# The y sums of a seven-product convolution on GpSimd: four sums of two blocks become eight sums of one

## The chip, the cores and the metric

The kernel runs on one core of a Trainium2 chip. The metric is the device time of one execution in microseconds, as the median of several executions. All times below are in microseconds unless marked ns.

## The reference

Sixteen images x of 1024 channels and 32 x 32 pixels go through three projections to 512 channels, a nonlocal coupling, a projection back and a group norm over the whole image, with the input added:

```python
t = einsum('oc,bchw->bohw', Wt, x)
p = einsum('oc,bchw->bohw', Wp, x)
g = einsum('oc,bchw->bohw', Wg, x)
# three Taylor terms of t and p, with constants alpha:
att = einsum('bkn,bn->bk', p_taylor, gf)      # three numbers for an image
y   = einsum('bk,bkn->bn', att, t_taylor)     # att0*a0 + att1*a1*t + att2*a2*t**2
z   = einsum('oc,bchw->bohw', Wz, y)
out = (z - mean(z)) * rsqrt(var(z) + 1e-5) * gn_w + gn_b + x
```

## The kernel before, in words

**Two phases.** The first phase (to about 1300 us) computes p and g of all images and sums up att. The second phase takes the images b = 0 to 15 once more: it computes t, from it w = t * (c2 * t + c1), which is y without its constant, then z = Wz y, the statistics of z, and the output. All matrix products are made from operands split in two parts, x = hi + lo, in three matmuls: hi*hi, hi*lo, lo*hi (L355 to L357). ScalarE casts the hi part (x_hi L611, y_hi L651), the vector engine (DVE) subtracts it from the raw values for the lo part (x_lo L907, y_lo L922).

**z in seven products.** y and Wz are cut into 2 x 2 blocks and multiplied in seven products instead of eight (`z_stage`, stages j = 0 to 6), for which sums of the y blocks are needed. A y block is 128 x 2 x 512: two column blocks, k = 0 and 1, `KZ` = 2 of them. `y_raw` holds Y11 and Y21 (doubled over even and odd images), Y12, Y22 and YT. GpSimd (POOL) forms, in `y_sums` (from L1220), four sums in place (L1218): Y11 = Y12 - Y11 for stage 4, YT = Y22 - Y11 for stage 1, Y12 = Y22 - Y12 for stage 3, and, after stage 1 has its y_lo, YT = Y21 - YT for stage 5. Stages 0, 2 and 6 take Y11, Y21 and Y22 as they are. Between the sums of two images GpSimd computes the channel factors of the image before (`channel_factors`, L1172 to L1180). In the last image GpSimd also makes the y_lo of stages 4 to 6 (L1253).

**Order of the work.** Every engine has its own program, written out by hand, in order, with semaphores between the engines. TensorE's body of image b: `t_group(b, 1)`, the projection of the second half of the pixels; in it, after its third and fifth x chunk, two tiny matmuls for the statistics of image b-1 (`stat_means` L400, which waits for the vector engine's aggregate L966, and `stat_squares` L405); `z_stage(b, 0)`; `t_group(b + 1, 0)`, the projection of the first half of the next image; then `z_stage(b, 1)` to `z_stage(b, 6)`. The last image has no next one, and its stages come in the order 0, 2, 1, 3, 4, 5, 6. A `t_group` reads the eight chunks of x in four pairs q = 0 to 3, and waits for the x_lo of each pair.

Alongside `t_group(b + 1, 0)` the other engines do the following, each in this order. ScalarE: the u of the second half (`t_to_u`, L628); x_hi of pair 1; copies of stage 0 (L661); x_hi of pair 2; finishing of row 4 of image b-1 (`finish`, L671, which waits for the vector engine's scaling, L1006) and its store; y_hi of stage 1; x_hi of pair 3; y_hi of stage 2; finishing of rows 5 to 7. The vector engine: the products w (`u_to_w`, L915); x_lo of pair 1; x_lo of pair 2; scaling of row 4 (L1006); y_lo of stage 1; x_lo of pair 3; y_lo of stage 2; scaling of rows 5 to 7; the products w of image b+1's first half; then the reads of z (L946), the y_lo of the later stages and the statistics (L957, L966). GpSimd: the four y sums of image b.

**Semaphores around the sums.** `w_ready` counts the products w (four for each half of an image, two column blocks of Y12 or Y11 first, then two of Y22 or Y21), `y_lo_ready` the y_lo blocks, `y_summed` the sums, four for an image. A y_hi of stage 1, 3, 4 or 5 waits in `y_split` (L643) for the count of its sum, with the same threshold for both blocks.

Of the kernel before, what the change touches and what calls it, by code (L numbers as in the profile page):

```python
# [17 lines left out]
SET = 4  # L18
# [9 lines left out]
STAGES = 7  # L28
# [7 lines left out]
KZ = KY // 2  # L36
# [5 lines left out]
def z_order(b):  # L42

    return (0, 2, 1, 3, 4, 5, 6) if isinstance(b, int) and b == NB - 1 else tuple(range(STAGES))
# [16 lines left out]
ALU = mybir.AluOpType  # L61
# [4 lines left out]
def rbf_nonlocal_block(nc, x, wt_t, wpg_t, wz, wz_t, gn_w, gn_b, out):  # L66
# [16 lines left out]
    with ctx:  # L83
# [3 lines left out]
        def sem(name):  # L87
            return ctx.enter_context(nc.semaphore(name))
# [38 lines left out]
        Y11, Y21 = [y_raw[:, 0:2, :], y_raw[:, 4:6, :]], [y_raw[:, 2:4, :], y_raw[:, 6:8, :]]  # L127
        Y12, Y22, YT = (y_raw[:, i:i + 2, :] for i in (8, 10, 12))
# [69 lines left out]
        w_ready = sem("w_ready")  # L198
        y_hi_ready = sem("y_hi_ready")
        y_lo_ready = sem("y_lo_ready")  # L200
        y_summed = sem("y_summed")
# [304 lines left out]
        def _(act):  # L506
# [124 lines left out]
            def y_from(j, odd):  # L631
                return (Y11[odd], YT, Y21[odd], Y12, Y11[odd], YT, Y22)[j]

            def y_split(b, j, odd):

                at = z_order(b).index(j)
                for k in range(KZ):
                    if j in (0, 2):
                        act.wait_ge(w_ready, SET * 2 * b + j + k + 1)
                    elif j == 6:  # L640
                        act.wait_ge(w_ready, SET * (2 * b + 2))
                    else:
                        act.wait_ge(y_summed, 4 * b + {1: 2, 3: 3, 4: 1, 5: 4}[j])  # L643
                    if k == 0:

                        if isinstance(b, int) and STAGES * b + at < 2:
                            act.wait_ge(prod_done, SET * STAGES * NB)
                        else:
                            act.wait_ge(z_done, SET * (STAGES * b + at - 1))
                    slot = 2 * ((at + odd) % 2) + k  # L650
                    nc.scalar.copy(y_hi[:, slot, :], y_from(j, odd)[:, k, :]).then_inc(y_hi_ready, 1)  # L651
# [57 lines left out]
            split_x(0, 1, 1)  # L709
            t_to_u(0, 0, 0)  # L710
            y_split(0, 0, 0)

            def body(b, odd, last=False):
# [18 lines left out]
                if last:  # L732
                    y_split(b, 2, odd)
                    copy_z1(b, odd)
                    y_split(b, 1, odd)
                    finish(b - 1, 4, 5)
                    y_split(b, 3, odd)
                    finish(b - 1, 5, MZ)
                else:
                    split_x(b + 1, 0, 1)  # L740
                    copy_z1(b, odd)
                    split_x(b + 1, 0, 2)
                    if not first:
                        finish(b - 1, 4, 5)
                    y_split(b, 1, odd)
                    split_x(b + 1, 0, 3)
                    y_split(b, 2, odd)
                    if not first:
                        finish(b - 1, 5, MZ)
                    t_to_u(b + 1, 0, 1 - odd)  # L750
# [408 lines left out]
        def _(pool):  # L1159
# [26 lines left out]
            def b_sums(b):  # L1186

                for c in range(2):
                    if isinstance(b, int) and c == 0:
                        pool.wait_ge(b12_early, 16)  # L1190
                    else:
                        pool.wait_ge(b_landed[R12], 16 * b + 16)
                    pool.wait_ge(b_lo_ready, KB * STAGES * b + 2 * c + 2)
                    b_sum(R11, R12, R11, c, ALU.subtract)
                    if isinstance(b, int) and c == 0:
                        pool.wait_ge(b22_early, 16)
                    else:
                        pool.wait_ge(b_landed[R22], 16 * b + 16)
                    pool.wait_ge(b_summed, 8 * b + 2 * c + 1)
                    b_sum(RT, R22, R11, c, ALU.subtract)  # L1200
                if isinstance(b, int):
                    for c in (0, 2):
                        pool.wait_ge(a_summed, c + 1)
                        nc.gpsimd.tensor_tensor(a21_raw[:, c:c + 2, :], a11_raw[:, c:c + 2, :],
                                                a21_raw[:, c:c + 2, :], ALU.subtract).then_inc(s3_ready, 1)
                for c in range(2):
                    pool.wait_ge(b_summed, 8 * b + 4)
                    b_sum(R12, R22, R12, c, ALU.subtract)
                for c in range(2):
                    pool.wait_ge(b_landed[R21], 16 * b + 16)  # L1210
                    pool.wait_ge(b_lo_ready, KB * (STAGES * b + 1) + 2 * c + 2)
                    b_sum(RT, R21, RT, c, ALU.subtract)

            b_sums(0)
            with pool.Fori(1, NB) as b:
                b_sums(b)
            def y_sum(dst, in0, in1):
                nc.gpsimd.tensor_tensor(dst, in0, in1, ALU.subtract).then_inc(y_summed, 1)  # L1218

            def y_sums(b, odd):  # L1220

                pool.wait_ge(w_ready, SET * (2 * b + 1) + 2)
                pool.wait_ge(y_lo_ready, KZ * STAGES * b + KZ)
                y_sum(Y11[odd], Y12, Y11[odd])
                pool.wait_ge(w_ready, SET * (2 * b + 2))
                pool.wait_ge(y_summed, 4 * b + 1)
                y_sum(YT, Y22, Y11[odd])
                pool.wait_ge(y_summed, 4 * b + 2)
                y_sum(Y12, Y22, Y12)
                pool.wait_ge(y_lo_ready, KZ * (STAGES * b + z_order(b).index(1) + 1))  # L1230
                y_sum(YT, Y21[odd], YT)

            y_sums(0, 0)
            pool.wait_ge(consts_ready, 1)
            pool.wait_ge(gn_landed, 32)
            channel_factors(0)
            y_sums(1, 1)
            with pool.Fori(1, NB // 2 - 1) as c:
                channel_factors(2 * c - 1)
                y_sums(2 * c, 0)  # L1240
                channel_factors(2 * c)
                y_sums(2 * c + 1, 1)
# [44 lines left out]
```

## Time and profile before

| | |
|---|---|
| median of 3 runs | 2655.45 (2654.43 to 2655.7) |
| the profiled execution | 2652.6 |
| its span, first to last instruction | 2650.8 |
| mean granted TensorE clock, share of full speed | 0.993 |
| TensorE busy | 2551.4 |
| vector engine busy | 1961.9 |
| ScalarE busy | 875.2 |
| GpSimd busy, 274 instructions | 553.6 |

The span is counted from the first to the last instruction in the profile, the execution's own time is 1.8 more. The profiled execution is 2.85 shorter than the median of the runs. Busy times of different engines overlap, so they don't add up to the span; a wait is idle time of an engine, named with the instruction that ended it. In rows, PE is TensorE, DVE the vector engine, ACT ScalarE and POOL GpSimd, and L stands for a line of the kernel.

### The profile page before, as it was taken

The numbers are of one execution on the slowest core, as the hardware profiler recorded it, in microseconds if no ns is written. First come the engines' busy times: TensorE is split into PE (matmuls) and PEld (weight loads), VectorE is DVE, ScalarE is ACT, GpSimd is POOL, SyncE is SP. The second block draws the span as 40 slices with busy tenths as digits, with TensorE's granted clock in tenths as the row PEclk, the third lists the DMA queues.
The fourth block names the chain that finished last, engine by engine and source line by source line (L and its number), as shares of the span: only waits on it lengthen the run. The fifth ranks groups of instructions, "written<-read, shape, count | busy, mean of one in ns | idle before, by whom it ended". The sixth has DMA issues, their size and how long they took to land.

```text
span 2650.8 us, 33913 instructions
## 1 busy us (share of the span) xinstructions
PE 2551.4 (96%) x11202; PEld 2098.8 (79%) x11202; DVE 1961.9 (74%) x2789; ACT 875.2 (33%) x1295; POOL 553.6 (21%) x274
## 2 busy tenths in 40 slices
PE   6999999999999999999999999999999999999995
PEld 5787777778777778777888888887888888888884
DVE  8766677776677776667867788777777777877778
ACT  4222222222222222222434333443334433344333
POOL 4321233331133332123011110111001110111103
PEclk8999999999999999999999999999999999999998
DMA  4111111111111111111425443553335434354334
GB/s 149 46 61 64 48 63 47 47 47 63 63 47 59 39 44 63 63 48 48 143 80 191 147 138 115 175 183 134 138 128 183 175 128 136 136 190 169 133 140 162
DMA packets 111385, 280.56 MB, mean 106 GB/s; under 512 B 7840, under 2 KB 7840, under 8 KB 111264
## 3 DMA queue, kind: packets, MB, share of 16 engines
q1 hardware_dynamic: 93984, 216.04, 24.3%
q10 hardware_dynamic: 17280, 62.92, 6.0%
q8 instruction: 74, 1.21, 0.2%
q14 instruction: 47, 0.39, 0.0%
HBM read 211.82 MB, written 67.11 MB: 105 GB/s over the span
## 4 chain that ended last, share of the span: by engine, by line
PE 75%; DVE 12%; issue 8%; ACT 3%; ACTq 0%; DVEq 0%; POOL 0%; POOLq 0%
PE bank_b L355 13%; PE bank_a L355 13%; PE bank_a L357 12%; PE bank_a L356 12%; PE bank_b L357 12%; PE bank_b L356 12%; DVE flat_t L808 3%; DVE split_b L790 3%; DVE x_lo L907 2%; DVE flat_t L796 2%; ACT x_hi L611 1%; DVE fin L1006 1%; ACT fin L671 1%; ACT y_hi L651 0%; ACT split_b L535 0%
## 5 line engine op out<-in xcount | busy, mean ns | idle before, releaser
L790 DVE TENSOR_TENSOR split_b<-flat_t,split_b 128x512 fp32r<-128x512 f32 x448 | 441.8, 992 | 348.2 <-ACT split_b L535 348.2
L535 ACT CAST split_b<-flat_t 128x512 fp32r<-128x512 f32 x448 | 278.7, 623 | 900.4 <-PE bank_a L357 426.7
L1184 POOL TENSOR_TENSOR flat_t<-flat_t 128x1024 f32<-128x1024 f32 x128 | 349.2, 2738 | 863.7 <-DVE split_b L790 859.6
L355 PE MATMUL bank_b<-split_b,split_a 128*128 128x512 f32 x768 | 301.6, 393 | 29.7 <-DVE split_b L790 29.6
L355 PE MATMUL bank_a<-split_b,split_a 128*128 128x512 f32 x768 | 300.6, 391 | 21.4 <-DVE split_b L790 21.4
L356 PE MATMUL bank_b<-split_b,split_a 128*128 128x512 f32 x768 | 300.5, 391 | 0.0
L357 PE MATMUL bank_b<-split_b,split_a 128*128 128x512 f32 x768 | 300.2, 391 | 0.0
L356 PE MATMUL bank_a<-split_b,split_a 128*128 128x512 f32 x768 | 299.4, 390 | 0.0
L357 PE MATMUL bank_a<-split_b,split_a 128*128 128x512 f32 x768 | 299.3, 390 | 0.0
L907 DVE TENSOR_TENSOR x_lo<-x_raw,x_hi 128x1024 fp32r<-128x1024 f32 x128 | 216.2, 1689 | 95.7 <-ACT x_hi L611 95.6
L611 ACT CAST x_hi<-x_raw 128x1024 fp32r<-128x1024 f32 x128 | 134.9, 1054 | 339.7 <-PE bank_a L357 180.8
L1218 POOL TENSOR_TENSOR y_raw<-y_raw 128x1024 f32<-128x1024 f32 x64 | 167.9, 2624 | 366.1 <-DVE y_raw L915 268.9
L808 DVE SCALAR_TENSOR_TENSOR flat_t<-flat_t 128x512 f32<-128x512 f32 x192 | 223.1, 1198 | 0.1
L651 ACT CAST y_hi<-y_raw 128x512 fp32r<-128x512 f32 x224 | 127.9, 620 | 264.4 <-PE bank_a L357 128.4
L355 PE MATMUL bank_b<-x_hi,w_hi 128*128 128x512 f32 x512 | 201.8, 394 | 11.3 <-DVE x_lo L907 11.1
L355 PE MATMUL bank_a<-x_hi,w_hi 128*128 128x512 f32 x512 | 201.5, 394 | 8.2 <-DVE x_lo L907 8.2
L671 ACT ACTIVATE fin<-fin,shift_b 128x1024 f32<-128x1024 f32 x120 | 138.3, 1152 | 187.9 <-DVE fin L1006 163.0
L357 PE MATMUL bank_b<-x_hi,w_lo 128*128 128x512 f32 x512 | 199.6, 390 | 0.0
L357 PE MATMUL bank_a<-x_hi,w_lo 128*128 128x512 f32 x512 | 199.6, 390 | 0.0
L356 PE MATMUL bank_b<-x_lo,w_hi 128*128 128x512 f32 x512 | 199.4, 389 | 0.0
L356 PE MATMUL bank_a<-x_lo,w_hi 128*128 128x512 f32 x512 | 199.4, 389 | 0.0
L355 PEld LDWEIGHTS bank_b<-split_b,split_a 128*128 128x128 f32 x768 | 145.2, 189 | 63.8 <-DVE split_b L790 16.8
(119 smaller groups left out, 4767.8 us busy)
## 6 DMA issues: line engine op xcount, KB each, us to landing
x_raw<-in_x_dram SPq DMA_DIRECT2D x132, 512.0 KB, 3.8
flat_t<-in_x_dram SPq DMA_DIRECT2D x61, 1024.0 KB, 4.9
fin<-in_x_dram SPq DMA_DIRECT2D x120, 512.0 KB, 5.2
out_dram<-fin ACTq DMA_DIRECT2D x116, 512.0 KB, 3.7
flat_t<-in_x_dram SPq DMA_DIRECT2D x4, 512.0 KB, 9.3
flat_t<-in_wpg_t_dram SPq DMA_DIRECT2D x4, 512.0 KB, 10.1
z_sb<-in_wt_t_dram SPq DMA_DIRECT2D x4, 512.0 KB, 5.3
z_sb<-in_wz_t_dram SPq DMA_DIRECT2D x4, 512.0 KB, 6.4
```

The costliest lines, as they stand in the source:

```text
L355: nc.tensor.matmul(bank, hi_w, hi_x, start=first, stop=False, skip_group_check=resumed)
L356: nc.tensor.matmul(bank, hi_w, lo_x, start=False, stop=False, skip_group_check=resumed)
L357: return nc.tensor.matmul(bank, lo_w, hi_x, start=False, stop=last, skip_group_check=resumed)
L535: nc.scalar.copy(b_hi[:, k, :], flat_t[:, 4 * B_FROM[j] + k, :]).then_inc(b_hi_ready, 1)
L611: nc.scalar.copy(x_hi[:, at:at + 2, :], x_raw[:, q % 2, :, :]).then_inc(x_hi_ready, 1)
L651: nc.scalar.copy(y_hi[:, slot, :], y_from(j, odd)[:, k, :]).then_inc(y_hi_ready, 1)
L671: nc.scalar.activation(row, row, ACT.Identity, bias=shift_b[:, m:m + 1]).then_inc(fin_done, 1)
L790: nc.vector.tensor_tensor(b_lo[:, k, :], flat_t[:, 4 * B_FROM[j] + k, :], b_hi[:, k, :].bitcast(FP32), ALU.subtract).then_inc(b_lo_ready, 1)
L808: nc.vector.scalar_tensor_tensor(out=tmp_b[:, n, :], in0=p_in, scalar=1.0, in1=g_in, op0=ALU.mult, op1=ALU.mult, accum_out=att_part[:, ord ...
L907: nc.vector.tensor_tensor(x_lo[:, at:at + 2, :], x_raw[:, q % 2, :, :], x_hi[:, at:at + 2, :].bitcast(FP32), ALU.subtract).then_inc(x_lo_r ...
L1184: nc.gpsimd.tensor_tensor(d, i0, i1, op).then_inc(b_summed, 1)
L1218: nc.gpsimd.tensor_tensor(dst, in0, in1, ALU.subtract).then_inc(y_summed, 1)
```

## The change

Each of the four sums is issued as two instructions of one column block (128 x 512 instead of 128 x 2 x 512). Each of the eight counts `y_summed` up, so the count runs to 8 for an image, and each has waits of its own: the first sum's block k for product k of the second half and y_lo block k of stage 0, the second sum's for the product and for the first sum's block k, the third sum's for the first sum's block k, and the fourth sum's for the y_lo block k of stage 1. On ScalarE a y_hi block k waits for the sum's block k. No other engine's program changes.

```diff
@@ -640,7 +640,7 @@
                     elif j == 6:
                         act.wait_ge(w_ready, SET * (2 * b + 2))
                     else:
-                        act.wait_ge(y_summed, 4 * b + {1: 2, 3: 3, 4: 1, 5: 4}[j])
+                        act.wait_ge(y_summed, 8 * b + {1: 2, 3: 4, 4: 0, 5: 6}[j] + k + 1)
                     if k == 0:
 
                         if isinstance(b, int) and STAGES * b + at < 2:
@@ -1214,21 +1214,25 @@
             b_sums(0)
             with pool.Fori(1, NB) as b:
                 b_sums(b)
-            def y_sum(dst, in0, in1):
-                nc.gpsimd.tensor_tensor(dst, in0, in1, ALU.subtract).then_inc(y_summed, 1)
+            def y_sum(dst, in0, in1, k):
+                nc.gpsimd.tensor_tensor(dst[:, k, :], in0[:, k, :], in1[:, k, :], ALU.subtract).then_inc(y_summed, 1)
 
             def y_sums(b, odd):
 
-                pool.wait_ge(w_ready, SET * (2 * b + 1) + 2)
-                pool.wait_ge(y_lo_ready, KZ * STAGES * b + KZ)
-                y_sum(Y11[odd], Y12, Y11[odd])
-                pool.wait_ge(w_ready, SET * (2 * b + 2))
-                pool.wait_ge(y_summed, 4 * b + 1)
-                y_sum(YT, Y22, Y11[odd])
-                pool.wait_ge(y_summed, 4 * b + 2)
-                y_sum(Y12, Y22, Y12)
-                pool.wait_ge(y_lo_ready, KZ * (STAGES * b + z_order(b).index(1) + 1))
-                y_sum(YT, Y21[odd], YT)
+                for k in range(KZ):
+                    pool.wait_ge(w_ready, SET * (2 * b + 1) + k + 1)
+                    pool.wait_ge(y_lo_ready, KZ * STAGES * b + k + 1)
+                    y_sum(Y11[odd], Y12, Y11[odd], k)
+                for k in range(KZ):
+                    pool.wait_ge(w_ready, SET * (2 * b + 1) + KZ + k + 1)
+                    pool.wait_ge(y_summed, 8 * b + k + 1)
+                    y_sum(YT, Y22, Y11[odd], k)
+                for k in range(KZ):
+                    pool.wait_ge(y_summed, 8 * b + k + 1)
+                    y_sum(Y12, Y22, Y12, k)
+                for k in range(KZ):
+                    pool.wait_ge(y_lo_ready, KZ * (STAGES * b + z_order(b).index(1)) + k + 1)
+                    y_sum(YT, Y21[odd], YT, k)
 
             y_sums(0, 0)
             pool.wait_ge(consts_ready, 1)
```

The next rows are of GpSimd in the loop over pairs of images: in the kernel before, the second, third and fourth sum of an even image. ISA and REGISTER_ALU are instructions of the sequencer, which compute a threshold or wait.

```order
L1226 ISA [waits w_ready]
L1218 TENSOR_TENSOR y_raw<-y_raw 128x1024 [waits y_summed]
L1228 REGISTER_ALU
L1218 TENSOR_TENSOR y_raw<-y_raw 128x1024 [waits y_summed]
L1230 ISA
L1218 TENSOR_TENSOR y_raw<-y_raw 128x1024 [waits y_lo_ready]
```

In the changed kernel the same place reads as follows.

```order
L1228 ISA [waits w_ready]
L1218 TENSOR_TENSOR y_raw<-y_raw 128x512 [waits y_summed]
L1227 REGISTER_ALU
L1228 REGISTER_ALU [waits w_ready]
L1218 TENSOR_TENSOR y_raw<-y_raw 128x512 [waits y_summed] x3
L1234 ISA
L1218 TENSOR_TENSOR y_raw<-y_raw 128x512 [waits y_lo_ready]
L1234 REGISTER_ALU
L1218 TENSOR_TENSOR y_raw<-y_raw 128x512 [waits y_lo_ready]
```

The three sums have become six, two and two in the same order, and the fourth sum's two blocks each have a wait for `y_lo_ready`. On ScalarE the y_hi pair of stage 1 and the x_hi of pair 3 behind it, in the loop, differ thus:

```order
 L649 ISA [waits y_summed]
 L651 CAST y_hi<-y_raw 128x512 [waits z_done]
+L643 REGISTER_ALU
 L651 CAST y_hi<-y_raw 128x512 [waits y_summed]
 L605 REGISTER_ALU [waits x_landed1]
 L611 CAST x_hi<-x_raw 128x1024 [waits x_used]
```

The order of the work is the same; one instruction that computes the second block's threshold is added ahead of it.

## Rows read from the trace of the kernel before

**Rows 1.** First part of the page: busy time, share of the span and instructions.

```profile
PE 2551.4 (96%) x11202; PEld 2098.8 (79%) x11202; DVE 1961.9 (74%) x2789; ACT 875.2 (33%) x1295; POOL 553.6 (21%) x274
```

**Rows 2.** Waits of TensorE from 1300 to 2651: engine, line, waited for, total, times, longest.

```profile
PE bank_b L355 <- DVE x_lo L907: 11.1, 8, 1.8
PE bank_a L355 <- DVE x_lo L907: 8.2, 7, 1.5
```

**Rows 3.** Timeline of TensorE, single rows: start, length, line, operation; idle before and releaser in brackets.

```profile
1314.98 0.50 PE L355 MATMUL bank_b<-x_hi,w_hi 128*128 128x512 f32 x1 [0.95 <-DVE x_lo L907]
...
1430.80 0.50 PE L355 MATMUL bank_a<-x_hi,w_hi 128*128 128x512 f32 x1 [0.33 <-DVE x_lo L907]
...
1935.00 0.50 PE L355 MATMUL bank_a<-x_hi,w_hi 128*128 128x512 f32 x1 [1.26 <-DVE x_lo L907]
...
2016.96 0.39 PE L356 MATMUL bank_b<-x_lo,w_hi 128*128 128x512 f32 x1
...
2017.18 0.39 PE L357 MATMUL bank_b<-x_hi,w_lo 128*128 128x512 f32 x1
...
2019.20 0.50 PE L355 MATMUL bank_b<-x_hi,w_hi 128*128 128x512 f32 x1 [1.62 <-DVE x_lo L907]
...
2065.62 0.28 PE L400 MATMUL bank_b<-mean_var,ones 128*128 128x2 f32 x2
...
2521.07 0.50 PE L355 MATMUL bank_b<-x_hi,w_hi 128*128 128x512 f32 x1 [0.24 <-DVE x_lo L907]
```

**Rows 4.** Timeline of the vector engine in image 8, 1999 to 2065.

```profile
1999.72 2.70 DVE L915 TENSOR_TENSOR y_raw<-bank_b,y_raw 128x512 f32<-128x512 f32 x4 [3.87 <-ACT y_raw L628]
...
2002.67 2.08 DVE L907 TENSOR_TENSOR x_lo<-x_raw,x_hi 128x1024 fp32r<-128x1024 f32 x1 [0.25 <-ACT x_hi L611]
...
2007.82 2.74 DVE L907 TENSOR_TENSOR x_lo<-x_raw,x_hi 128x1024 fp32r<-128x1024 f32 x1 [3.08 <-ACT x_hi L611]
...
2010.48 1.27 DVE L1006 SCALAR_TENSOR_TENSOR fin<-z_sb,scale_a,fin 128x1024 f32<-128x1024 f32 x1
...
2014.29 1.29 DVE L922 TENSOR_TENSOR y_lo<-y_raw,y_hi 128x512 fp32r<-128x512 f32 x2 [2.54 <-ACT y_hi L651]
...
2015.77 3.38 DVE L907 TENSOR_TENSOR x_lo<-x_raw,x_hi 128x1024 fp32r<-128x1024 f32 x1 [0.18 <-ACT x_hi L611]
...
2064.46 0.59 DVE L966 BATCH_NORM_AGGREGATE mean_var<-stats 128x2 f32<-128x96 f32 x1 [0.18 <-DVE stats L957]
```

**Rows 5.** Timeline of GpSimd in image 8, the first, second and fourth sum.

```profile
2001.25 2.41 POOL L1218 TENSOR_TENSOR y_raw<-y_raw 128x1024 f32<-128x1024 f32 x1 [11.54 <-DVE y_raw L915]
...
2003.74 3.26 POOL L1218 TENSOR_TENSOR y_raw<-y_raw 128x1024 f32<-128x1024 f32 x1
...
2015.67 2.40 POOL L1218 TENSOR_TENSOR y_raw<-y_raw 128x1024 f32<-128x1024 f32 x1 [6.19 <-DVE y_lo L922]
```

**Rows 6.** Instructions by line, GpSimd on y_raw: count, shortest/median/longest in ns, first and last start.

```profile
L1253 POOL TENSOR_TENSOR y_lo<-y_raw,y_hi x6: 1296/1302/1307, 2604.4 to 2616.7; 128x512 fp32r<-128x512 f32 x6
```

**Rows 7.** Timelines of GpSimd and the vector engine in the first phase, 1212 to 1218.

```profile
1212.05 2.73 POOL L1184 TENSOR_TENSOR flat_t<-flat_t 128x1024 f32<-128x1024 f32 x1
...
1214.73 2.86 POOL L1184 TENSOR_TENSOR flat_t<-flat_t 128x1024 f32<-128x1024 f32 x1
...
1212.44 2.88 DVE L808 SCALAR_TENSOR_TENSOR flat_t<-flat_t 128x512 f32<-128x512 f32 x1
```

**Rows 8.** Timeline of ScalarE in image 8, 2015 to 2018.

```profile
2015.64 1.13 ACT L651 CAST y_hi<-y_raw 128x512 fp32r<-128x512 f32 x2
```

**Rows 9.** Waits of the vector engine from 2030.6 to 2065.1, image 8.

```profile
DVE y_lo L922 <- ACT y_hi L651: 1.3, 4, 0.5
```

**Rows 10.** Timelines of GpSimd, the vector engine and TensorE in the last image.

```profile
2585.57 2.39 POOL L1218 TENSOR_TENSOR y_raw<-y_raw 128x1024 f32<-128x1024 f32 x1 [9.98 <-DVE y_raw L915]
...
2586.75 4.56 DVE L922 TENSOR_TENSOR y_lo<-y_raw,y_hi 128x512 fp32r<-128x512 f32 x2
...
2603.54 0.47 PE L355 MATMUL bank_b<-y_hi,wz_split 128*128 128x512 f32 x1 [2.47 <-DVE z_sb L946]
```

## The prediction

> **What bounds the kernel now.** I read the busy shares first. TensorE is busy 2551.4 us, 96% of the span [rows 1], so only its idle time can be won. The waits of TensorE in the second phase come next [rows 2]: the one large entry is the vector engine's x_lo, 11.1 + 8.2 = 19.3 us in 15 waits. TensorE's own rows show where [rows 3]. The wait at 1314.98 (0.95) lies ahead of the first y sum and stays. The other 14, 18.35 us in all, fall one to an image, always at the last pair of x chunks of the projection of image b+1: 0.33 for b = 1, then alternately about 1.62 (even b) and 1.27 (odd b) for b = 2 to 13, and 0.24 for b = 14. The idle time counts from a modelled end; from start to start it is 2019.20 - 2017.18 = 2.02 where the pitch is 0.22 to 0.23, so 1.79 is lost where the row says 1.62, and 20.7 in all.
>
> Why x_lo is late is seen on two engines in image 8. At 2015.67 GpSimd starts its fourth sum, 2.40 long, to 2018.07 [rows 5]; the vector engine's x_lo starts at 2015.77 and takes 3.38, to 2019.15 [rows 4]. It ends 1.08 after the sum. The same stands at 2002.67: the same instruction on the same shape is 2.08 long and ends 1.09 after the first sum. The other way round too: the second sum, started at 2003.74 while x_lo ran to 2004.75, ends at 2007.00, 2.25 after x_lo. So a vector instruction with both inputs in SBUF and a y sum take turns, and who comes second waits for the whole of the first.
>
> **The change, part by part.**
>
> *More instructions.* 64 sums of 2.40 [rows 5] become 128 of half the size. A GpSimd subtraction of 128x512 is in the trace, in the last image, 1.302 [rows 6]. A pair costs 2.604, so 0.20 more; 64 pairs add 13 us to the 553.6 us that GpSimd is busy in the span [rows 1], beside its own idle time. By itself that costs nothing; the turns it takes are counted below.
>
> *The fourth sum, YT = Y21 - YT.* Today it waits for both y_lo of stage 1, done at 2015.58 [rows 4]. Its first half will need only the first, done about 2015.0. By then the second y_lo has its turn (two take 1.29 together, from 2014.29), so the half starts behind it, at about 2015.58. A full sum that waits ends 2.25 after the vector instruction, 0.15 under its own 2.40; a half then ends 1.30 - 0.15 = 1.15 after, at 2016.73. x_lo has been waiting since 2015.77 and ends 1.08 later, at 2017.81 instead of 2019.15. That is 1.34 earlier, provided that x_lo gets in between the halves. Bounds: 0, if it waits for both (2016.73 + 1.30 + 1.08 = 2019.11); and the whole 1.79. I take 1.3, because the nearest row shows the turn. In the first phase a sum of 1212.05 ends at 1214.78 and the next starts at 1214.73, with no gap; the vector instruction that had waited since 1212.44 still ends at 1215.32, half a microsecond into the second sum, which stretches to 2.86 [rows 7].
>
> A rule of the Trainium skill speaks against this: "GPSIMD Engine Reference", 2.1 Instruction dispatch, says that a GpSimd core goes on to the next instruction as soon as its own share is done, without waiting for the others. If that kept the turn with GpSimd over both halves, the gain would be 0 instead of 1.3 for an image; rows 7 show a turn given up between two such instructions, so I go by the rows.
>
> *The first three sums.* The first may start after one product of the second half instead of two; four take 2.70 [rows 4], so 0.67 earlier (2000.58). Six halves at 1.30 with gaps of 0.03 to 0.08, with x_lo in turn at 2002.67 and 2007.82, bring the second x_lo to an end at 2009.2 to 2009.4 (now 2010.56), the sixth half to 2010.3 to 2010.5, and the scaling of row 4, which queues behind x_lo and now meets that half, to 2011.4 to 2011.6 (now 2011.75). Scaling, the finish on ScalarE, the y_hi of stage 1 and the last x_hi hang on each other, so the last x_lo comes 0.2 to 0.3 earlier still. In odd images the sixth half and x_lo become ready within 0.05 of each other and I count 0 there.
>
> *ScalarE.* Its y_hi pairs of stages 1, 3, 4 and 5 get a wait of their own for the second half. The pair of stage 2 has one for each block today and takes 1.13 for the two [rows 8]: nothing is added.
>
> *What is late next.* When TensorE comes earlier, the next thing it needs from this chain is the mean for the statistics matmul: the aggregate ends at 2064.46 + 0.59 = 2065.05 and the matmul runs at 2065.62 [rows 3, 4], 0.57 to spare. The vector engine must therefore come earlier as well. From 2030.6 on it has 1.3 of waits for y_hi [rows 9], which TensorE's own progress sets, so these shrink with it; with 0.57 that allows 1.87 for an image, plus what its queue wins before. The second half of the fourth sum takes its turn behind x_lo and delays the following y_lo to 2017.81 + 1.15 + 0.55 = 2019.5, now 2019.7: no loss. So 1.3 to 1.5 still fits.
>
> *The last image.* It has no projection to hide behind. The first y_lo of its second stage starts at 2586.75 and waits for the first sum, which runs to 2587.96; it ends 0.55 later as in rows 7, about 2588.5, and TensorE waits for it [rows 10]. With halves the first two are through by about 2587.5, so it ends 0.46 earlier. The third stage would gain more (its y_lo no longer waits behind a whole third sum), but the wait at 2603.54 (2.47, for a z read queued behind three scalings and their turns) takes it back. I count 0.46.
>
> *Sum.* Six even images at 1.5 and six odd ones at 1.3 make 16.8; b = 1 and b = 14 lose their whole waits, 0.50 + 0.41 from start to start; with the last image 18.2. The profiled execution took 2652.6 us, so 2634.4 on its account. It lies 2.85 under the median of the runs, 2655.45, so against that: 2637.
>
> **Rivals.**
> 1. *All of it goes.* If x_lo comes another 0.3 earlier, no image waits: 20.7, with 0.5 to 1.5 in the last image, 2633. For it: the natural start is 2017.41, only 0.4 below my 2017.8. Against: odd images, where the earlier start brings nothing.
> 2. *The vector engine's chain takes over.* If the second half of the fourth sum pushes the y_lo, the scalings and the products behind them back by a whole turn (1.15), TensorE waits for the mean at the statistics matmul, and the gain of an image is capped at 1.87 - 1.15 = 0.72: 12 x 0.72 + 0.9 + 0.46 = 10.0, so 2645. It decides once the products of image b+1 come over half a microsecond later than now. Against: what that half takes behind x_lo, the first gave back ahead of it.
> 3. *No turn between the halves.* Both halves run ahead of x_lo: 2019.11, as now; 2655. It needs GpSimd to keep its turn where nothing waits between its instructions. Rows 7 speak against it. The rule of the Trainium skill's "GPSIMD Engine Reference" named above would lead here.
> 4. *Slower.* Both halves run ahead of x_lo, and the six smaller ones, each asking for a turn, catch the scaling of row 4 as well at the worst moment: x_lo of 2007.82 behind a half (2010.2), the scaling behind another (2010.2 + 1.15 + 1.09 = 2012.4, now 2011.75). The last x_lo is then 0.7 late in 14 images, 9.8 us: 2665. It decides when the gaps between halves exceed about 0.2 and the vector engine loses every tie; the gap of two sums in rows 5 is 0.08.
> That the change does not do what it says is excluded by the order of instructions: eight half sums stand there, with their own waits.
>
> **How the numbers follow.** 0.62 for the forecast, 0.13 for rival 1, 0.12 for rival 2, 0.08 for rival 3, 0.05 for rival 4. About 0.2%, or 5.3 us, is what a measurement here tells from no change. The forecast and rivals 1 and 2 are faster by more: 0.87; rival 3 is the same, 0.08; rival 4 slower, 0.05. The range takes in the forecast and rivals 1 and 2, with 2 to 3 us beyond each for the unknown turns: 2631 to 2648; it leaves out rivals 3 and 4, 0.13.
>
> **What would show it.** The waits of TensorE for x_lo fall from 19.3 to under 6 us (0.95 of which stays). The last x_lo of an image takes about 2 instead of 3.38, and ends 1.1 after a half of 1.3. GpSimd shows 128 half sums, its busy time up by 10 to 20. The starts at 1430.80 and 2521.07 lie 13 images apart, 83.9 for one; that falls to about 82.5. It is wrong if x_lo stays at 3.4 (rival 3), if the statistics matmul shows waits for the mean (rival 2), or if the scaling of row 4 comes later against the projection than now (rival 4).

## The result, and the profile after

Median 2633.70 (2630.56 to 2633.97, 4 runs) against 2655.57 (2654.43 to 2659.01, 4 runs) of the kernel before: 21.9 us less, a ratio of 0.9913 with a 95% interval of 0.9896 to 0.9930. The profiled execution took 2633.79, its span 2632.0.

Where the time went is seen when both spans are cut at the statistics matmul (L400) of the first, the 14th and the 15th image: up to there, 13 images, one image, and the rest with the last image. The first view is of the kernel before; columns are the stretch, its length, busy time and count of TensorE, its weight loads, vector engine, ScalarE and GpSimd, TensorE's granted clock, and DMA.

```profile
0.00:1394.43 1394.43, 1342.29 (x5870) 1104.15 (x5871) 1004.75 (x1535) 390.21 (x670) 366.84 (x144) 0.99 0.19 63
1394.43:2484.80 1090.37, 1072.23 (x4734) 883.00 (x4732) 830.49 (x1093) 421.68 (x546) 153.52 (x104) 1.00 0.43 151
2484.80:2567.46 82.66, 82.42 (x366) 67.94 (x364) 62.76 (x85) 32.53 (x42) 11.76 (x8) 1.00 0.44 153
2567.46:2650.81 83.35, 54.48 (x237) 43.75 (x235) 63.91 (x79) 30.82 (x37) 21.51 (x18) 0.88 0.47 177
```

The same of the changed kernel:

```profile
0.00:1395.70 1395.70, 1344.47 (x5871) 1106.12 (x5871) 1004.47 (x1535) 390.19 (x670) 366.64 (x148) 0.99 0.19 63
1395.70:2465.10 1069.40, 1069.38 (x4733) 883.52 (x4732) 813.17 (x1093) 421.76 (x546) 184.46 (x156) 1.00 0.45 154
2465.10:2547.22 82.12, 82.12 (x365) 68.02 (x364) 61.71 (x85) 32.55 (x42) 13.79 (x12) 1.00 0.44 154
2547.22:2631.95 84.73, 55.91 (x237) 44.96 (x235) 63.69 (x79) 31.12 (x37) 24.11 (x22) 0.85 0.46 174
```

The 13 images took 1090.37 and take 1069.40, 20.97 less; the next one 0.54 less; the last stretch takes 1.38 more, and the part ahead of the first cut 1.27 more, though the change touches nothing there. Together 18.86, the difference of the two spans. TensorE now shows as busy in all of the 1069.40, yet some 1.5 of it could still be won: kernels below with the same matmuls take 1067.67 to 1068.11, and part of what is left are starts a little too far apart, which no row shows as idle (image 8, below). Its waits in the second phase (the same view as [rows 2], lines of over 0.8 but those for the statistics):

```profile
PE bank_b L355 <- DVE z_sb L946: 3.5, 1, 3.5
PE bank_b L355 <- DVE x_lo L907: 1.0, 1, 1.0
PE bank_a L355 <- DVE y_lo L922: 0.9, 1, 0.9
```

Of the 19.3 us for x_lo only the wait of the first image is left. Image 8, vector engine (answers to [rows 4]):

```profile
1998.09 2.38 DVE L907 TENSOR_TENSOR x_lo<-x_raw,x_hi 128x1024 fp32r<-128x1024 f32 x1 [3.60 <-ACT x_hi L611]
2000.39 1.27 DVE L1006 SCALAR_TENSOR_TENSOR fin<-z_sb,scale_a,fin 128x1024 f32<-128x1024 f32 x1
...
2004.19 1.29 DVE L922 TENSOR_TENSOR y_lo<-y_raw,y_hi 128x512 fp32r<-128x512 f32 x2 [2.53 <-ACT y_hi L651]
2005.67 2.06 DVE L907 TENSOR_TENSOR x_lo<-x_raw,x_hi 128x1024 fp32r<-128x1024 f32 x1 [0.18 <-ACT x_hi L611]
```

GpSimd, in the same image the first, third, sixth, seventh and eighth half (answers to [rows 5]):

```profile
1990.86 1.29 POOL L1218 TENSOR_TENSOR y_raw<-y_raw 128x512 f32<-128x512 f32 x1 [10.88 <-DVE y_raw L915]
...
1993.36 2.28 POOL L1218 TENSOR_TENSOR y_raw<-y_raw 128x512 f32<-128x512 f32 x1
...
1998.10 1.28 POOL L1218 TENSOR_TENSOR y_raw<-y_raw 128x512 f32<-128x512 f32 x1
...
2004.97 1.69 POOL L1218 TENSOR_TENSOR y_raw<-y_raw 128x512 f32<-128x512 f32 x1 [5.58 <-DVE y_lo L922]
2006.61 2.27 POOL L1218 TENSOR_TENSOR y_raw<-y_raw 128x512 f32<-128x512 f32 x1
```

The seventh half, the first one of the fourth sum, starts at 2004.97 beside the second y_lo and ends at 2006.66; x_lo, waiting since 2005.67, ends 1.07 after it, at 2007.73, 2.06 long instead of 3.38. The eighth half starts at 2006.61, before the seventh has ended, and still lets x_lo in between: it ends 1.15 after x_lo. TensorE, which needs this x_lo (answers to [rows 3]):

```profile
2007.46 0.39 PE L357 MATMUL bank_b<-x_hi,w_lo 128*128 128x512 f32 x1
2007.79 0.50 PE L355 MATMUL bank_b<-x_hi,w_hi 128*128 128x512 f32 x1
```

The start after x_lo comes 0.33 after the one before it, where 2.02 stood and 0.23 is the pitch.

### The profile page after: what moved, and what is told of

Same layout as the page of the kernel before. It is cut to its first block, busy times and chain, and to the rows that moved or that the text cites. A ratio compares the mean times of both kernels' runs of the same rounds, so it can differ in the third digit from the quotient of the medians.

```text
span 2632.0 us, 34003 instructions
## 1 busy us (share of the span) xinstructions
PE 2551.9 (97%) x11202; PEld 2102.6 (80%) x11202; DVE 1943.0 (74%) x2789; ACT 875.6 (33%) x1295; POOL 589.0 (22%) x338
## 4 chain that ended last, share of the span: by engine, by line
PE 82%; DVE 10%; issue 6%; ACT 1%; DMA 0%; DVEq 0%; SPq 0%; POOL 0%; ACTq 0%; POOLq 0%
PE bank_b L355 14%; PE bank_a L355 14%; PE bank_a L357 14%; PE bank_a L356 14%; PE bank_b L356 14%; PE bank_b L357 14%; DVE flat_t L808 3%; DVE split_b L790 3%; DVE flat_t L796 1%; DVE split_a L780 1%; ACT split_b L535 0%; DMA flat_t<-in_wpg_t_dram 0%; DVE y_lo L922 0%; DVE x_raw L1006 0%; DVE z_sb L946 0%
## 5 line engine op out<-in xcount | busy, mean ns | idle before, releaser
L355 PE MATMUL bank_a<-split_b,split_a 128*128 128x512 f32 x768 | 301.4, 392 | 21.5 <-DVE split_b L790 21.5
L1218 POOL TENSOR_TENSOR y_raw<-y_raw 128x512 f32<-128x512 f32 x128 | 204.7, 1630 | 335.7 <-DVE y_raw L915 258.2
L907 DVE TENSOR_TENSOR x_lo<-x_raw,x_hi 128x1024 fp32r<-128x1024 f32 x128 | 179.0, 1398 | 103.8 <-ACT x_hi L611 103.7
L922 DVE TENSOR_TENSOR y_lo<-y_raw,y_hi 128x512 fp32r<-128x512 f32 x218 | 164.6, 773 | 48.6 <-ACT y_hi L651 48.6
```

The source lines that it names most:

```text
L355: nc.tensor.matmul(bank, hi_w, hi_x, start=first, stop=False, skip_group_check=resumed)
L907: nc.vector.tensor_tensor(x_lo[:, at:at + 2, :], x_raw[:, q % 2, :, :], x_hi[:, at:at + 2, :].bitcast(FP32), ALU.subtract).then_inc(x_lo_r ...
L922: nc.vector.tensor_tensor(y_lo[:, slot, :], raw[:, k, :], y_hi[:, slot, :].bitcast(FP32), ALU.subtract).then_inc(y_lo_ready, 1)
L1218: nc.gpsimd.tensor_tensor(dst[:, k, :], in0[:, k, :], in1[:, k, :], ALU.subtract).then_inc(y_summed, 1)
```

## The experiments

Times of 4 or 5 runs each (8 for sums one to three alone). "13 images" and "last" are the second and fourth stretch of the tables above; "z read" is TensorE's wait for a z read in the last image; "clock fell" says whether the granted clock stood at 0.5 behind that wait. Each ratio is to runs of the kernel before in the same rounds; the stretches, the wait and the clock are those of one profiled execution of each kernel.

| kernel | median | ratio to before, 95% interval | 13 images | last | z read | clock fell |
|---|---|---|---|---|---|---|
| before | 2655.57 | | 1090.37 | 83.35 | 2.47 | no |
| the change | 2633.70 | 0.9913 (0.9896 to 0.9930) | 1069.40 | 84.73 | 3.54 | yes |
| only the fourth sum in halves | 2636.63 | 0.9931 (0.9918 to 0.9945) | 1073.86 | 84.77 | 2.43 | yes |
| only sums one to three in halves | 2648.40 | 0.9974 (0.9964 to 0.9985) | 1084.99 | 85.44 | 3.60 | yes |
| halves, first sum not started early | 2639.52 | 0.9942 (0.9928 to 0.9956) | 1074.58 | 85.34 | 4.55 | yes |
| halves, ScalarE waits for both | 2633.52 | 0.9920 (0.9906 to 0.9934) | 1069.14 | 84.69 | 3.49 | yes |
| whole sums, the fourth later | 2628.66 | 0.9904 (0.9888 to 0.9919) | 1068.11 | 81.23 | 0.35 | no |
| halves, the fourth later | 2628.76 | 0.9902 (0.9887 to 0.9917) | 1067.67 | 81.00 | 1.45 | no |
| halves, the fourth later in the last image | 2629.57 | 0.9907 (0.9892 to 0.9922) | 1069.20 | 81.05 | 1.43 | no |
| no sums | 2625.56 | 0.9891 (0.9876 to 0.9906) | 1067.91 | 78.20 | none | no |

The theory is that of the prediction, turns: a y sum and a vector instruction with both inputs in SBUF hold each other up for the whole of an instruction, and x_lo of the last pair now waits for half a sum. The rivals are that the earlier start of the sums, the finer waits on ScalarE, or the smaller size itself brings the gain. The diffs are against the changed kernel unless said otherwise; `...` stands for lines left out, and thresholds that only follow a new count of `y_summed` are not shown.

### Only the fourth sum in halves

```diff
-                for k in range(KZ):
-                    pool.wait_ge(w_ready, SET * (2 * b + 1) + k + 1)
...
+                pool.wait_ge(w_ready, SET * (2 * b + 1) + 2)
+                pool.wait_ge(y_lo_ready, KZ * STAGES * b + KZ)
+                y_sum(Y11[odd], Y12, Y11[odd])
...
                 for k in range(KZ):
                     pool.wait_ge(y_lo_ready, KZ * (STAGES * b + z_order(b).index(1)) + k + 1)
                     y_sum(YT, Y21[odd], YT, k)
```

> Sums one to three are whole, only the fourth is two halves. Theory (turns: x_lo of the last pair waits for one half of the fourth sum instead of all of it): x_lo starts as in the kernel before and ends 1.3 earlier. Even images keep a wait of about 0.4 from start to start, odd ones 0.1 or none, b = 1 and 14 none; 17 us less than before, 2638 to 2640, x_lo of the last pair about 2.05 long. Rival (the earlier start of the first sum and the shorter first three sums bring the chain forward, and the fourth matters little): 2650 or more.

Measured 2636.63, 1.4 below the expected range and 19.0 under the 2655.66 of the kernel before in these rounds; the 13 images give 16.5 of it. In image 8 of its trace, TensorE, the vector engine and GpSimd:

```profile
2010.07 0.50 PE L355 MATMUL bank_b<-x_hi,w_hi 128*128 128x512 f32 x1 [0.31 <-DVE x_lo L907]
...
2007.96 2.06 DVE L907 TENSOR_TENSOR x_lo<-x_raw,x_hi 128x1024 fp32r<-128x1024 f32 x1 [0.18 <-ACT x_hi L611]
...
2007.25 1.68 POOL L1220 TENSOR_TENSOR y_raw<-y_raw 128x512 f32<-128x512 f32 x1 [5.59 <-DVE y_lo L922]
```

x_lo is 2.06 long, and the wait of 0.31 (0.47 beyond the pitch from start to start, as the matmul before it starts at 2009.37) is what the theory left for even images. The rival, 2650 or more, falls: the halving of this one sum brings most of the gain.

### Only sums one to three in halves

```diff
-                for k in range(KZ):
-                    pool.wait_ge(y_lo_ready, KZ * (STAGES * b + z_order(b).index(1)) + k + 1)
-                    y_sum(YT, Y21[odd], YT, k)
+                pool.wait_ge(y_lo_ready, KZ * (STAGES * b + z_order(b).index(1) + 1))
+                y_sum(YT, Y21[odd], YT)
```

> Sums one to three are halves, the fourth is whole. Theory of turns: only the 0.4 by which the scaling of row 4 comes earlier is left, so the waits for x_lo fall from about 1.62 and 1.27 to 1.2 and 0.9: 5 us less, 2650, x_lo of the last pair still 3.4 long. Rival (the first three sums do it): 2638 or less.

Measured 2648.40, 7.3 less; the 13 images give 5.4. In its trace TensorE's waits for x_lo in the second phase, and x_lo of the last pair in image 8:

```profile
PE bank_b L355 <- DVE x_lo L907: 8.1, 7, 1.3
PE bank_a L355 <- DVE x_lo L907: 6.1, 7, 1.1
```

```profile
2012.01 3.38 DVE L907 TENSOR_TENSOR x_lo<-x_raw,x_hi 128x1024 fp32r<-128x1024 f32 x1 [0.18 <-ACT x_hi L611]
```

x_lo is 3.38 long as before, and the waits fell from 19.3 to 14.2 because it starts earlier, 33.74 after the statistics matmul in image 8 where it was 34.23. The parts nearly add up: 16.5 + 5.4 = 21.9 in the 13 images, against 21.0 for both.

### The first sum not started early

```diff
-                    pool.wait_ge(w_ready, SET * (2 * b + 1) + k + 1)
+                    pool.wait_ge(w_ready, SET * (2 * b + 1) + KZ)
```

> The changed kernel, but both halves of the first sum wait for two products, as the whole sum did. Theory: the six halves then end 0.7 later, the scaling of row 4 and the last x_lo come 0.4 to 0.5 later, and even images wait 0.4 to 0.5 for x_lo again, as with only the fourth sum split: 2636 to 2637. Rival (the start of the first sum does not matter, the halves of sums one to three do by their turns): 2633 to 2634.

Measured 2639.52, 2.5 above the expectation, in the expected direction. The 13 images take 5.2 more than with the change. Counted between statistics matmuls, even images b = 2 to 12 lose 0.57 on average, a little over the 0.4 to 0.5 expected, and odd ones 3 to 13 lose 0.29, where nothing had been expected. Of the rest 0.6 lies in the last image, with a z read wait of 4.55 and a granted clock that fell for longer. Waits for x_lo are back:

```profile
PE bank_b L355 <- DVE x_lo L907: 3.6, 7, 1.0
```

So the halves of sums one to three help through the earlier start of the first of them. Halved without it they are no gain at all: 1074.58 for the 13 images here, 1073.86 with the three sums whole.

### ScalarE waits for both halves

```diff
-                        act.wait_ge(y_summed, 8 * b + {1: 2, 3: 4, 4: 0, 5: 6}[j] + k + 1)
+                        act.wait_ge(y_summed, 8 * b + {1: 2, 3: 4, 4: 0, 5: 6}[j] + KZ)
```

> The changed kernel, but on ScalarE each y_hi block waits for both halves of its sum, as before the change. Theory of turns: the sums that the next y_hi need have long been done in all images but the last, so nothing changes there; in the last image the y_hi of stage 1 start up to 1.7 later. 2633 to 2635. Rival (the finer waits on ScalarE bring part of the gain): 2638 or more.

Measured 2633.52: no change. The finer waits on ScalarE bring nothing that can be measured.

### Whole sums, the fourth one later

```diff
-                pool.wait_ge(y_lo_ready, KZ * (STAGES * b + z_order(b).index(1) + 1))
+                pool.wait_ge(y_lo_ready, KZ * (STAGES * b + z_order(b).index(1) + 2))
                 y_sum(YT, Y21[odd], YT)
```

This is the kernel before with one number changed.

> All four sums are whole as in the kernel before, but the fourth waits for the y_lo of the stage that follows stage 1, so it meets the scalings of rows 5 to 7 and not the last x_lo. Theory of turns: x_lo of the last pair is 1.22 long and TensorE does not wait for it in any image: 20 us less than before, and in the last image the scalings ahead of the z read lose their turn with the fourth sum, 2 us more: 2632 to 2636, the same as with halves. Rival (the smaller size, or the sum's earlier end, brings the gain): 2655, no change.

Measured 2628.66, below the expected range of 2632 to 2636: 27 us less than before, and lower than the change. In the traces the 14 images gave 22.8 of it, where 20 had been counted, and the last stretch 2.1, as counted. In image 8 of its trace, the vector engine and GpSimd:

```profile
2002.80 1.22 DVE L907 TENSOR_TENSOR x_lo<-x_raw,x_hi 128x1024 fp32r<-128x1024 f32 x1 [0.18 <-ACT x_hi L611]
...
2006.34 3.43 DVE L1006 SCALAR_TENSOR_TENSOR fin<-z_sb,scale_a,fin 128x1024 f32<-128x1024 f32 x1
...
2005.31 3.38 POOL L1218 TENSOR_TENSOR y_raw<-y_raw 128x1024 f32<-128x1024 f32 x1 [8.80 <-DVE y_lo L922]
```

x_lo is 1.22 long and meets nothing. The fourth sum now takes its turn against a scaling (3.43 long), and TensorE waits for neither. So the sums need not be smaller: what made TensorE wait was the place of the fourth one beside the last x_lo.

The two kernels were then run once more in the same rounds.

> The changed kernel once more, on the same chip and beside the same runs as whole sums moved later. If the two differ by the last image's wait for the z read (3.5 against 0.4) and the granted clock that fell behind it, it takes 2633 to 2634, and its last stretch again shows a wait of 3.5 and a fallen clock.

> Whole sums, the fourth one moved one y_lo stage later, once more: 2628 to 2629.5, 4 to 5 under the changed kernel in the same rounds, with no fallen clock in the last image. Rival (the gap of 5 between the two came from different chips or rounds): within 2 of the changed kernel.

Measured 2633.42 (2631.82 to 2635.29) for the change and 2629.53 (2628.08 to 2630.71) for whole sums moved later, 5 runs each, beside 2653.33 before: ratios of 0.9925 (0.9911 to 0.9938) and 0.9911 (0.9898 to 0.9925). The gap of 3.9, just under the 4 to 5 expected, holds: no time of the one reaches into those of the other, though the intervals of the two ratios overlap. The change again waited 3.5 for the z read in the last image, and the clock fell again; the other kernel did neither.

### Halves, the fourth sum later

In all images, and then in the last image alone:

```diff
-                    pool.wait_ge(y_lo_ready, KZ * (STAGES * b + z_order(b).index(1)) + k + 1)
+                    pool.wait_ge(y_lo_ready, KZ * (STAGES * b + z_order(b).index(1) + 1) + k + 1)
```

> Eight halves as in the changed kernel, and the fourth sum's wait for the y_lo of the stage that follows stage 1, as in the run with whole sums moved later. Theory: in the images before the last no wait is left to win over the whole sums moved later; in the last one the first y_lo keeps its half microsecond and the y_lo of stage 1 does not wait: 2626 to 2628.5, 0 to 2 under the run with whole sums moved later. Rival (halves cost something that the moved sum uncovers): above 2629.

```diff
+                    at = z_order(b).index(3 if isinstance(b, int) and b == LAST else 1)
-                    pool.wait_ge(y_lo_ready, KZ * (STAGES * b + z_order(b).index(1)) + k + 1)
+                    pool.wait_ge(y_lo_ready, KZ * (STAGES * b + at) + k + 1)
```

> The changed kernel, but in the last image alone the fourth sum's halves wait for the y_lo of stage 3 instead of stage 1, so they come behind the scalings of rows 5 to 7. Theory: the two turns they take from those scalings (2.31 and 2.32 instead of 1.28 each in the changed kernel's trace) go, TensorE's wait for the z read falls from 3.5 to about 1.4, and the stretch at half clock that follows it may go too: 2 to 4 us less than the changed kernel, 2630 to 2632. Rival (that wait is set by the y_lo and reads of z themselves): no change, 2633 to 2634.

Measured 2628.76 and 2629.57. The first is not told apart from whole sums moved later: once the fourth sum is out of the way, halves add nothing that can be measured, and both expectations of it miss by a little (2626 to 2628.5, and above 2629). The second is 0.4 under its expected range and 4.1 under the change. In the traces the last stretch gives 3.7 of that: the wait is 2.1 shorter (3.54 to 1.43), and the clock no longer falls.

### No sums

This kernel leaves out the four sums, so its z is another: stages 1 and 5 take Y22 in place of YT, stages 3 and 4 the products as they are, and `y_split` waits for the products.

```diff
-                        act.wait_ge(y_summed, 8 * b + {1: 2, 3: 4, 4: 0, 5: 6}[j] + k + 1)
+                        act.wait_ge(w_ready, SET * (2 * b + 2))
-                return (Y11[odd], YT, Y21[odd], Y12, Y11[odd], YT, Y22)[j]
+                return (Y11[odd], Y22, Y21[odd], Y12, Y11[odd], Y22, Y22)[j]
```

> The four y sums are left out: stages 1 and 5 take Y22 in place of YT, stages 3 and 4 the products as they are, so z is another; all matmuls, splits and waits for the products stay. It gives the floor, what the y sums still cost in any form. Theory of turns: no wait for x_lo after the first image, and the waits of the last image (4.8 in the profile before) go too: 20.5 + 5 less than before, 2628 to 2631. If the y sums cost something besides turns at the last pair, it is lower.

Measured 2625.56, 2.4 under the range. The last image is not the reason: its stretch gave 5.2 in the traces, where 5 had been counted. The 14 images ahead of it gave 23.0 instead of 20.5, since a wait costs more than was counted for it (below). The medians differ by 30.1, the spans of the two profiled executions by 27.6. The floor for the 13 images is 1067.91; the change stands 1.5 above it, whole sums moved later 0.2. What they still cost is in the last image, 81.23 against 78.20.

## Why the prediction came out as it did

**The cause** held. In the images before the last, TensorE's waits for the last x_lo were what could be won, and x_lo took turns with the fourth sum. The half ended 1.18 after the second y_lo and x_lo 1.07 after the half; 1.15 and 1.08 had been taken from [rows 4, 5, 7]. With only this sum halved, even images kept a wait of 0.47 from start to start, where 1.79 - 1.34 = 0.45 was worked out.

**What a wait costs** was sized too low, and with it the bound of 20.7. From one statistics matmul to the next, image 8 took 84.08 in the kernel before; without sums an image takes 82.12, as image 13 does here:

```profile
1981.54:2065.62 84.08, 82.46 (x365) 67.94 (x364) 63.95 (x85) 32.42 (x42) 11.81 (x8) 1.00 0.43 150
```

```profile
2380.72:2462.84 82.12, 82.12 (x366) 68.02 (x365) 59.58 (x85) 32.53 (x42) 1.34 (x4) 1.00 0.43 154
```

So the wait of image 8 cost 1.96, not 1.79. Part of the difference is that the matmuls behind the one at 2019.20 [rows 3] come 0.34 and 0.24 apart, where the pitch is 0.22 to 0.23, at a granted clock of 1.00; why, no run shows.

```profile
2019.54 0.40 PE L356 MATMUL bank_b<-x_lo,w_hi 128*128 128x512 f32 x1
2019.78 0.40 PE L357 MATMUL bank_b<-x_hi,w_lo 128*128 128x512 f32 x1
```

Against 82.12, the 14 images had 23.3 to give, and the change took 21.5.

**No turn between the halves** (rival 3): did not happen. The rule named there, "GPSIMD Engine Reference", 2.1 Instruction dispatch in the Trainium skill, says that a GpSimd core starts its next instruction once its own share of the last is done. The trace fits it, as the eighth half starts 0.05 before the seventh ends; but x_lo got its turn all the same, so keeping the turn did not follow.

**The first three sums** were sized too low as well. The halves follow each other at 1.25 (1990.86 and 1992.11 for the first two), where gaps of 0.03 to 0.08 on top of 1.30 had been taken. In image 8 the sixth half and the second x_lo start within 0.01 of each other, and it is x_lo that waits (2.38 long), while the scaling runs its plain 1.27; the prediction had x_lo ahead and the scaling caught. The last x_lo starts 0.37 earlier there against the statistics matmul (2005.67 - 1971.81 = 33.86, before 2015.77 - 1981.54 = 34.23) instead of 0.2 to 0.3. The two matmuls that these are counted from, in the changed kernel and in the one before:

```profile
1971.81 0.28 PE L400 MATMUL bank_a<-mean_var,ones 128*128 128x2 f32 x2
```

```profile
1981.54 0.28 PE L400 MATMUL bank_a<-mean_var,ones 128*128 128x2 f32 x2
```

In odd images, where 0 was counted, it starts 0.44 earlier (in image 7, 33.43 after the statistics matmul, before 33.87). There too the sixth half runs ahead of the second x_lo and is over before the scaling:

```profile
1915.25 1.29 POOL L1218 TENSOR_TENSOR y_raw<-y_raw 128x512 f32<-128x512 f32 x1
...
1915.67 1.95 DVE L907 TENSOR_TENSOR x_lo<-x_raw,x_hi 128x1024 fp32r<-128x1024 f32 x1 [4.03 <-ACT x_hi L611]
1917.54 1.27 DVE L1006 SCALAR_TENSOR_TENSOR fin<-z_sb,scale_a,fin 128x1024 f32<-128x1024 f32 x1
```

So nearly all of the waits went, as rival 1 had it, with 0.13: 21.5 us in the 14 images instead of 17.7. Images 1 and 14 lost their waits wholly, as counted, and gave 0.63 and 0.54 where 0.50 and 0.41 stood. By an estimate from these two, 0.13 for an image or 1.8 of the missing 3.8 is the price of a wait, and the other 2.0 the earlier x_lo.

**Rival 2** did not come. The aggregate of image 8 and its matmul:

```profile
2053.01 0.59 DVE L966 BATCH_NORM_AGGREGATE mean_var<-stats 128x2 f32<-128x96 f32 x1 [0.18 <-DVE stats L957]
...
2054.17 0.28 PE L400 MATMUL bank_b<-mean_var,ones 128*128 128x2 f32 x2
```

It ends at 2053.60, 0.57 ahead of the matmul as before. The vector engine came earlier together with TensorE; its waits for y_hi in this stretch fell from 1.3 [rows 9] to 0.4.

**The last image** is the term of the sum that failed outright, with the wrong sign: 0.46 less was counted, 1.38 more was measured. Up to the z read it went as forecast. The wait for the first y_lo fell from 1.4 to 0.9, and the next one, 0.9 before, went, so TensorE came to the z read 1.66 earlier (31.95 after the statistics matmul, before 33.61). The read itself, first before and then after, started only 0.58 earlier (34.67, before 35.25):

```profile
2602.71 0.68 DVE L946 SCALAR_TENSOR_TENSOR z_sb<-bank_b,z_sb 128x512 f32<-128x512 f32 x1
```

```profile
2581.89 0.68 DVE L946 SCALAR_TENSOR_TENSOR z_sb<-bank_b,z_sb 128x512 f32<-128x512 f32 x1
```

So the wait for it grew from 2.47 to 3.54, and TensorE went on 0.59 earlier than before (35.49 after the statistics matmul, before 36.08), near the 0.46 counted. What the prediction had at nothing is that the granted clock would fall behind this wait:

```profile
2582.71 0.57 PE L355 MATMUL bank_b<-y_hi,wz_split 128*128 128x512 f32 x1 [3.54 <-DVE z_sb L946]
```

```profile
2582.80:2586.20 3.40, 3.40 (x9) 2.61 (x10) 3.40 (x6) 1.12 (x2) 2.52 (x2) 0.52 1.01 278
```

```profile
2603.60:2607.00 3.40, 3.40 (x15) 2.83 (x16) 3.40 (x6) 1.15 (x2) 2.56 (x2) 1.00 0.96 307
```

In 3.4 us behind the wait TensorE got through 9 matmuls at a granted clock of 0.52, the lower of its two levels (1.2 GHz), and through 15 in the kernel before (second view) at 1.00 (2.4 GHz). From there to the last statistics matmul (at 2612.80, before at 2631.99) the change takes 30.09, the kernel before 28.45: 1.64 more, and another 0.33 comes behind that matmul.

**GpSimd's busy time** grew by 35.4 (553.6 to 589.0), not by 10 to 20. A half that waits for its turn counts as busy: the third one in image 8 is 2.28 long. By itself that costs nothing.

**The sum**: 18.2 was forecast, 18.9 came in the profiled executions and 21.9 in the medians. In the profile two misses of opposite sign, +3.8 in the images and -1.8 in the last one, partly cancel, and 1.27 more was lost in the first phase, where the clock fell to 0.50 at 907 us and in the kernel before did not. The forecast of 2637 was 3.3 too high, within its range; on the profiled executions it was 0.6 off, and this closeness is luck. The medians fell by 3.0 more than the spans, because the profiled execution of the kernel before was a short one (2652.6 against a median of 2655.57), that of the change was not.

## What to carry to other kernels

Where an instruction of a tuned kernel is much longer than its median, look for the instruction of another engine that it takes turns with, and for which of the two sits on the path. Then ask first whether the other one can be moved: here one changed threshold did as much as halving all sums, and more in the last image. Halving shortens the wait for a turn but does not remove it. And what is won ahead of a further wait is passed on only as far as the thing waited for comes earlier too: in the last image TensorE came 1.66 earlier to a read that came 0.58 earlier, and then the clock fell.

## What was not expected of the hardware

The clock that TensorE is granted stood at 0.50 to 0.52 behind the wait for the z read in six traces, after waits of 2.43 to 4.55; in the two longest, 3.60 and 4.55, it was at 0.50 before the wait had ended. It did not fall in the four traces of changed kernels where that wait was 0.35 to 1.45, nor in the kernel before after 2.47. What sets 2.43 and 2.47 apart stays open, and so it is not shown that the wait makes the clock fall. Single short falls also stand in the first phase of some executions, where all these kernels have the same program: at 907 us in the change, at 358, 436, 985, 1065, 1142 and 1222 us in six others, each within 15 us of a wait of 2.0 that TensorE has there for a split; the kernel before has that wait ahead of 907 us too, and no fall. The one at 907 us let through 8 matmuls in 3.3 us, where 15 go in 3.4 us at 1.00. By an estimate from these rows some 1.5 us go with each fall, so differences of 1 to 2 us between single executions may be no more than that.

That the chip lets a waiting instruction in between two GpSimd instructions of one program that follow without a gap was read from the first phase [rows 7] and held in every image. "SBUF — State Buffer", SBUF: two separate sides in the Trainium skill, says that of a vector instruction with two SBUF inputs and a GpSimd instruction that reads SBUF, whichever starts first blocks the other for the whole instruction; the lengths of 3.38, 2.06 and 1.22 for the same x_lo behind a whole sum, a half and none agree.
